# Normalisations moved from VectorE to ScalarE, and row shifts in two bf16 parts, in an adaLN transformer layer on one core

## What was changed

The four `tensor_scalar` of each normalisation (subtract the mean, multiply by 1/sigma), on VectorE, become four `activation` of ScalarE (Identity, with `rstd` as scale and an offset as bias). The offset, minus the mean times 1/sigma, is made by GpSimd in one more 128x4 instruction behind the root. On VectorE the four were laid over two slots; on ScalarE they stand together in one slot, that of the first two before. The row maxima are split into two bf16 parts in place of three: two small VectorE instructions and their waits fall away for each group of heads, the transposed tile has 8 rows in place of 12, and each of the DMAs into the packed q writes two rows in place of three.

```diff
             def rsqrt(ready, done, count):
                 pool.wait_ge(ready, count)
-                nc.gpsimd.tensor_tensor(rstd[:, :], vareps[:, :], minus_half[:, :], ALU.pow).then_inc(done, 1)
+                nc.gpsimd.tensor_tensor(rstd[:, :], vareps[:, :], minus_half[:, :], ALU.pow).then_inc(root_ready, 1)
+                roots[1] += 1
+                pool.wait_ge(root_ready, roots[0] + roots[1])
+                nc.gpsimd.tensor_tensor(offset[:, :], moments[:, 0, :], rstd[:, :], ALU.mult).then_inc(done, 1)
...
+            def normalize(src, ready, count, signal, dst=norm):
+                act.wait_ge(ready, count)
+                for t in range(NT):
+                    last = nc.scalar.activation(dst[:, t, 0:P], src[:, t, :], ACT.Identity, scale=rstd[:, t:t + 1],
+                                                bias=offset[:, t:t + 1])
+                last.then_inc(signal, 1)
...
             def linear(row):
+                yield LN_ATTN_AT + LN_SLOTS
+                act.wait_ge(transposed, 3 * row + 1)
+                normalize(bank[:, 6, :].rearrange("p (t n) -> p t n", n=P), rstd_ready, row * LNS + LN_ATTN + 1,
+                          norm_ready)
                 yield T_ATTN_AT + 1
                 copy_T(row, 1, pT, 7, ln_cols[:, 0:1], ln_cols[:, 1:2])
+                yield LN_X1_AT + LN_SLOTS
+                normalize(x1, rstd_ready, row * LNS + LN_X1 + 1, norm_ready)
+                yield LN_H_AT + LN_SLOTS
+                normalize(h, rstd_ready, row * LNS + LN_H + 1, norm_ready)
...
-            def normalize(at, src, rstd_signal, count, signal, dst=norm):
-                dve.wait_ge(rstd_signal, count)
-                for t in range(NT):
-                    if t == 2:
-                        yield at + 1
-                    last = V.tensor_scalar(dst[:, t, 0:P], src[:, t, :], moments[:, 0, t:t + 1], rstd[:, t:t + 1],
-                                           ALU.subtract, ALU.mult)
-                last.then_inc(signal, 1)
...
                 step(V.tensor_copy(shift[:, g, :, :, 0], exact))
                 settle()
-                step(V.tensor_tensor(shift_rest[:, :, :], exact, shift[:, g, :, :, 0], ALU.subtract))
-                settle()
-                step(V.tensor_copy(shift[:, g, :, :, 1], shift_rest[:, :, :]))
-                settle()
-                V.tensor_tensor(shift[:, g, :, :, 2], shift_rest[:, :, :], shift[:, g, :, :, 1], ALU.subtract)\
+                V.tensor_tensor(shift[:, g, :, :, 1], exact, shift[:, g, :, :, 0], ALU.subtract)\
                     .then_inc(shift_ready, 1)
```

More of the change, by code:

```diff
@@ L33 @@
 LNS = 4
-DVE_STEPS = 80
+DVE_STEPS = 72
 LAG_S2 = 16 + 8
@@ L85 @@
 PARTS = 3
+SHIFT_PARTS = 2
 SLICES = 8
@@ L104 @@
 for _name, _n in (("ident", P), ("causal", P), ("blockdiag", P), ("half_mask", HEADS // 2), ("cos", 4 * HD),
-                  ("sin", 4 * HD), ("first_three", 1), ("rank", E), ("ones", P),
+                  ("sin", 4 * HD), ("first_two", 1), ("rank", E), ("ones", P),
                   ("tile_starts", TILES), ("slot_tiles", SLOT_TILES), ("upto", E * E), ("tokens", TILES),
@@ L131, in constants @@
     put("sin", 0.5 * np.concatenate([-np.sin(ang), np.sin(ang)], -1))
-    put("first_three", p % HD < PARTS)
+    put("first_two", p % HD < SHIFT_PARTS)
     put("rank", np.broadcast_to(np.arange(E) - E, (P, E)))
@@ L189, in build @@
         rstd = sb("rstd", [P, NT])
+        offset = sb("offset", [P, NT])
         norm = sb("norm", [P, NT, P])
@@ L232, in build @@
         negmax = sb("negmax", [P, HG, HJ, NT])
-        shift = sb("shift", [P, HG, NT, HJ, PARTS], BF16)
-        shift_rest = sb("shift_rest", [P, NT, HJ])
-        shiftT = sb("shiftT", [PARTS * HJ, 2, S], BF16)
+        shift = sb("shift", [P, HG, NT, HJ, SHIFT_PARTS], BF16)
+        shiftT = sb("shiftT", [SHIFT_PARTS * HJ, 2, S], BF16)
         yT = sb("yT", [P, HG, S])
@@ L302, in build @@
         var_ready = sem("var_ready")
+        root_ready = sem("root_ready")
         rstd_ready = sem("rstd_ready")
@@ L525, in softmax_row @@
                         r = KR * (j % 2) + SLICES - 2
-                        sp.dma_start(q_pairs[r:r + SLICES * (PARTS - 1) + 1:SLICES, g, j, :],
-                                     shiftT[PARTS * j:PARTS * (j + 1), g % 2, :]).then_inc(shift_landed[g % 2], 16)
+                        sp.dma_start(q_pairs[r:r + SLICES * (SHIFT_PARTS - 1) + 1:SLICES, g, j, :],
+                                     shiftT[SHIFT_PARTS * j:SHIFT_PARTS * (j + 1), g % 2, :]).then_inc(shift_landed[g % 2], 16)
                 if has_next:
@@ L594, in pause @@
                 nc.gpsimd.tensor_tensor(pauses[:, k:k + 1], minus_half[:, 0:1], minus_half[:, 1:2], ALU.mult)                    .then_inc(paused[k], 1)
+            roots = [0, 0]
             def rsqrt(ready, done, count):
                 pool.wait_ge(ready, count)
-                nc.gpsimd.tensor_tensor(rstd[:, :], vareps[:, :], minus_half[:, :], ALU.pow).then_inc(done, 1)
+                nc.gpsimd.tensor_tensor(rstd[:, :], vareps[:, :], minus_half[:, :], ALU.pow).then_inc(root_ready, 1)
+                roots[1] += 1
+                pool.wait_ge(root_ready, roots[0] + roots[1])
+                nc.gpsimd.tensor_tensor(offset[:, :], moments[:, 0, :], rstd[:, :], ALU.mult).then_inc(done, 1)
             def query_blocks(row, c):
@@ L699, in _ @@
             softmax_row(None, 1, 2)
+            so_far = roots[1]
             with pool.Fori(1, B - 2) as i:
+                roots[:] = [(i - 1) * (LNS + 1) + so_far, 0]
                 softmax_row(i - 1, i + 1, i + 2)
+                assert roots[1] == LNS + 1, roots
+            roots[:] = [(B - 3) * (LNS + 1) + so_far, 0]
             softmax_row(B - 3, B - 1, None)
@@ L733, in copy_T @@
                 nc.scalar.activation(dst[:, :], bank[:, b, :], ACT.Identity, scale=w, bias=bias).then_inc(hT_ready, 1)
+            def normalize(src, ready, count, signal, dst=norm):
[4 more added lines that the diff above has]
+                last.then_inc(signal, 1)
             def inputs(row):
+                yield LN_X_AT + LN_SLOTS
+                if not is_row(row, 0):
+                    act.wait_ge(transposed, 3 * row)
+                normalize(x, rstd_ready, row * LNS + LN_X + 1, norm_ready)
                 if is_row(row, 0):
@@ L785, in finish @@
                 nc.scalar.activation(pT[:, :], bank[:, 4, :], ACT.Identity).then_inc(pT_ready, 1)
+                yield LN2_AT + LN_SLOTS
+                act.wait_ge(gb_landed, 16 * row + 16)
+                normalize(h_kept, rstd2_ready, row + 1, norm2_ready, rows)
                 yield T2_AT + 1
@@ L812, in softmax_row @@
                             act.wait_ge(shift_landed[g % 2], i * 16 * HJ * 2 + 16 * HJ)
-                        nc.scalar.activation(shiftT[:, g % 2, :], bank[0:PARTS * HJ, 5, :], ACT.Identity)\
+                        nc.scalar.activation(shiftT[:, g % 2, :], bank[0:SHIFT_PARTS * HJ, 5, :], ACT.Identity)\
                             .then_inc(shiftT_ready, 1)
@@ L1094, in shift_rows @@
                 for t in range(NT):
-                    last = mm(tile(bank[0:PARTS * HJ, 5, :], t), shift[:, g, t].rearrange("p j s -> p (j s)"),
+                    last = mm(tile(bank[0:SHIFT_PARTS * HJ, 5, :], t), shift[:, g, t].rearrange("p j s -> p (j s)"),
                               ident_b[:, :], start=True, stop=True)
@@ L1265, in variances @@
                 settle()
-                step(V.tensor_scalar(mean, mean, 0.5, None, ALU.mult))
+                step(V.tensor_scalar(mean, mean, -0.5, None, ALU.mult))
                 step(V.tensor_tensor(diff, diff, diff, ALU.mult))
@@ L1327, in inputs @@
                 dve.wait_ge(x_landed, 16 * row + 16)
-                yield from layer_norm(row, LN_X, x, EPS, *((None, 0) if is_row(row, 0) else (transposed, 3 * row)))
+                if not is_row(row, 0):
+                    dve.wait_ge(norm_ready, row * LNS)
+                yield from variances(LN_X_AT, x, EPS, var_ready)
                 for t in range(NT):
@@ L1364, in linear @@
                 dve.wait_ge(attn_transposed, row + 1)
-                yield from layer_norm(row, LN_ATTN, tiles(6), 4 * EPS, None, 0)
+                yield from variances(LN_ATTN_AT, tiles(6), 4 * EPS, var_ready)
                 yield X1_AT
@@ L1377, in linear @@
                 dve.wait_ge(x1_ready, row + 1)
-                yield from layer_norm(row, LN_X1, x1, EPS, None, 0)
+                yield from variances(LN_X1_AT, x1, EPS, var_ready)
                 yield LN_H_AT
                 dve.wait_ge(h_ready, row + 1)
-                yield from layer_norm(row, LN_H, h, EPS, None, 0)
+                yield from variances(LN_H_AT, h, EPS, var_ready)
             def keys(row, core):
@@ L1420, in finish @@
                 dve.wait_ge(gb_landed, 16 * row + 16)
-                yield from normalize(LN2_AT + LN_SLOTS, h_kept, rstd2_ready, row + 1, norm2_ready, rows)
```

(2 more changed lines are left out.)

## What the kernel has to compute

```python
h = _layernorm(x) * (1 + ca) + sa
# linear attention: q, k = rope(silu(h Wq)), rope(silu(h Wk)); causal q k^T, no softmax;
# out = layernorm(energy v * sigmoid(h Wg1 Wg2)) * ln_w + ln_b, then @ Wo
x = x + ga * attn(h)
h = _layernorm(x) * (1 + cb) + sb
# ffn: h = h + msa(layernorm(h) * ln1_w + ln1_b)      softmax attention, 16 heads of 8
#      h = h + moe(layernorm(h) * ln2_w + ln2_b)      8 experts, argmax routing
x = x + gb * ffn(h)
```

## The kernel as it stood

| | |
|---|---|
| median of 3 runs | 1029.51 us (1028.47 to 1035.77) |
| the profiled execution: its time, its span | 1033.03 us, 1030.7 us |
| PE busy | 791.9 us, 77% |
| DVE busy | 684.1 us, 66% |
| ACT busy | 449.8 us, 44% |
| POOL busy | 285.6 us, 28% |
| chain that ended last | PE 30%, DVE 28%, issue 24%, POOL 8%, ACT 5% |
| lines of the chain | negmax L1492 11%, exps L821 3%, norm L1277 3%, stats L1256 3% |
| one batch in mid-run | the projection L1046 starts at 432.81 us and next at 535.07 us in the chain |

### One profiled run, no edit

One profiled execution on the slowest core, in us unless ns is written; L12 is line 12 of the kernel. 1 busy time (PEld: TensorE's weight loads), 2 busy tenths in 40 slices (PEclk: granted clock), 3 DMA queues, 4 the chain that ended last, 5 costly groups with the idle time before them and its releaser, 6 DMA issues.

```text
span 1030.7 us, 16843 instructions
## 1 busy us (share of the span) xinstructions
PE 791.9 (77%) x4956; PEld 358.4 (35%) x5027; DVE 684.1 (66%) x1812; ACT 449.8 (44%) x866; POOL 285.6 (28%) x285
## 2 busy tenths in 40 slices
PE   4625887788888788878888888778878778835996
PEld 1311332233223322332233223322332232225996
DVE  3454886298838983898388848984888288242453
ACT  1002046704571457145714571457145627613663
POOL 2322202502250234022502341134113111022564
PEclk9866699998999999999998999999989999976999
DMA  4104000300130023001300230023001301064442
GB/s 131 52 18 142 1 2 19 124 21 18 45 123 21 1 59 123 20 8 51 123 21 1 59 123 20 1 59 120 24 2 42 119 25 43 1 203 142 128 124 57
DMA packets 60553, 62.31 MB, mean 60 GB/s; under 512 B 8243, under 2 KB 56136, under 8 KB 60512
## 3 DMA queue, kind: packets, MB, share of 16 engines
q1 hardware_dynamic: 56608, 52.60, 17.5%
q0 software_dynamic: 3328, 8.41, 2.3%
q10 hardware_dynamic: 576, 0.79, 0.2%
HBM read 35.96 MB, written 23.84 MB: 58 GB/s over the span
## 4 chain that ended last, share of the span: by engine, by line
PE 30%; DVE 28%; issue 24%; POOL 8%; ACT 5%; another core or an unknown queue 2%; DMA 1%; POOLq 1%; DVEq 0%; SPq 0%; ACTq 0%
DVE negmax L1492 11%; PE bank L1123 6%; PE bank L902 6%; POOL out L715 3%; PE bank L1081 3%; PE bank L1108 3%; DVE scores_m L1299 3%; DVE norm L1277 3%; ACT exps L821 3%; DVE stats L1256 3%; PE bank L884 2%; PE bank L925 2%; PE bank L954 1%; POOL h L634 1%
## 5 line engine op out<-in xcount | busy, mean ns | idle before, releaser
L821 ACT ACTIVATE exps<-bank 128x512 f32<-128x512 f32 x512 | 293.2, 596 | 244.3 <-PE bank L1108 208.9
L1492 DVE TENSOR_REDUCE negmax<-bank 128x1 f32<-128x512 f32 x512 | 335.4, 682 | 38.7 <-PE bank L1081 20.6
L1081 PE MATMUL bank<-k_packed,q_pairs 128*128 128x512 bf16 x468 | 184.0, 400 | 81.4 <-DVE negmax L1492 76.1
L1108 PE MATMUL bank<-q_pairs,k_packed 128*128 128x512 bf16 x486 | 181.7, 385 | 35.1 <-ACT exps L821 29.2
L599 POOL TENSOR_TENSOR rstd<-vareps,minus_half 128x4 f32<-128x4 f32 x40 | 40.7, 1018 | 500.4 <-DVE vareps L1270 500.4
L1123 PE MATMUL bank<-exps,vones 128*32 128x512 f32 x1024 | 139.0, 616 | 11.8 <-ACT yT L826 11.8
L1081 PEld LDWEIGHTS bank<-k_packed,q_pairs 128*128 128x128 bf16 x512 | 48.3, 97 | 282.1 <-DVE negmax L1492 238.1
L1299 DVE TENSOR_TENSOR scores_m<-bank,table 128x1024 f32<-128x1024 f32 x64 | 77.9, 1221 | 23.3 <-PE bank L902 23.0
L1108 PEld LDWEIGHTS bank<-q_pairs,k_packed 128*128 128x128 bf16 x512 | 49.1, 100 | 113.8 <-ACT exps L821 84.1
L902 PE MATMUL bank<-q_blocks,kT 64*128 64x512 f32 x256 | 77.2, 687 | 4.2 <-POOL q_blocks L607 2.0
L607 POOL TENSOR_TENSOR q_blocks<-qT,table 128x1024 f32<-128x1024 f32 x32 | 59.7, 1896 | 43.0 <-ACT qT L754 43.0
(11 more groups left out here) (168 smaller groups left out, 1034.8 us busy)
## 6 DMA issues: line engine op xcount, KB each, us to landing
k_packed<-packed_rows SPq DMA_DIRECT2D x32, 256.0 KB, 2.7
q_pairs<-packed_rows SPq DMA_DIRECT2D x128, 64.0 KB, 2.4
q_blocks<-slots SPq DMA_DIRECT2D x40, 192.5 KB, 2.5
packed_rows<-parts SPq DMA_DIRECT2D x24, 256.0 KB, 2.9
packed_rows<-parts SPq DMA_DIRECT2D x8, 384.0 KB, 2.6
packed_rows<-parts SPq DMA_DIRECT2D x24, 128.0 KB, 2.8
x<-in_x SPq DMA_DIRECT2D x8, 256.0 KB, 8.0
rows<-modulation SPq DMA_DIRECT2D x8, 256.0 KB, 8.2
```

Of the source, the lines that this page charges most:

```text
L821: nc.scalar.activation(exps[:, w % EXP_RING, j, :], bank[:, 2 + m % 2, :], ACT.Exp, scale=SCALE)\
L1081: mm(bank[:, a % 2, :], tile(q_pairs[:, g, j], t), k_part(g, j), start=True, stop=True)\
L1108: mm(bank[:, 2 + m % 2, :], tile(k_part(g, j), t), q_pairs[:, g, j], start=True, stop=True).then_inc(s2_mm, 1)
L1492: V.tensor_reduce(negmax[:, g, j, t:t + 1], bank[:, a % 2, :], AX, ALU.max, negate=True)\
```

## Measured

Change in run time: +2.7%.

The changed kernel takes 1059.88 us (median of 4 runs, 1059.74 to 1060.2) against 1032.64 us before in the same comparison: a ratio of 1.027, 95% interval 1.0239 to 1.0301. It is 27 us slower.

The account below looks back on a forecast made before the run. VectorE was taken to set the pace where the change acts. 1029.5 us, less 24 over seven overlapped batches, plus 5 in the first batch and tail, gave about 1010 us, with 8 chances in 10 between 994 and 1028 us.

Parts of the forecast that it names:

- a gain of 24 us: Seven overlapped batches: a net 3.4 us saved in each, 24 us in all.
- VectorE sets the pace ... spared 7.9 us per batch: Where the change acts, VectorE (busy 11.57 of 13 us) paces; it is spared 7.9 us per batch, some 7.3 there.
- The split's part: Splits of the row maxima: two steps of about 0.2 us fall away, some 1.7 us per batch over four groups.
- I estimate 0.8 us of new waiting for each of the four blocks: ScalarE's four normalisation blocks between exponentials: 0.8 us of new waiting each, 3.2 us per batch.
- 0.7: Overlapped batches: 0.7 us per batch taken off because TensorE, busy 10.37 of 13 us, leaves no room for all the rest.
- The strongest rival in the prediction: ScalarE's blocks of four delay exponentials, TensorE and maxima: about 1040 us; slower by over 1% was given 0.09.
- The first batch and the tail lie bare, 5 us back: First batch and tail: ScalarE's block about 0.6 us longer, GpSimd's offset about 0.2 us, six times, 5 us lost.
- The fifth normalisation: Slot 22 of a batch: this block comes before the first exponential and costs nothing.

## Review

### Why the prediction was wrong

The prediction was 1010 us, 2% faster; the kernel became 2.7% slower, 1059.88 against 1032.64 us. The main cause has two halves. One, 14.7 us, is the place of VectorE's loop in its program, which the sum did not have. The other, 12.6 us of span with that place put back, is the time that ScalarE's blocks and their waits take, from its exponentials in the overlapped batches and in the open ahead of them. For the seven intervals from one batch's projection to the next, the sum had a gain of 24 us, and a loss of 5 us outside them. Measured, with the loop's place put back, were a loss of 4.7 us in these intervals, a loss of 8.9 us ahead of them and a gain of 1.0 us behind.

- **Half of it was in no term of the sum: the place of VectorE's loop in its program.** The change takes 44 VectorE instructions out ahead of the loop over the batches. Since then VectorE waits 2.3 us for nothing visible at each of the four jumps back to the loop's head, TensorE idles 2.5 us for it and then runs at 0.50 of its clock. An interval with a jump took 109.25 us, the one without 104.59. With 44 idle instructions put back ahead of the loop and all else as changed, the kernel took 1045.2 us and the gaps were gone; with 170 added to the kernel before, it took 1055.5 us and had the same four gaps. The instruction queue q14 moved 0.15 or 0.16 MB in all kernels without gaps and 0.33 MB in both with them. The Trainium skill, page "Runtime: NRT & Kernel Launch", section "Instruction fetch mechanics", describes this: the instruction memory of most engines holds two blocks that are prefetched in sequence, and a jump to a target outside them has to fetch first. The doubled traffic and the two shifts agree. That the gap is this fetch is inferred; which boundary the loop crosses no run here shows, and the page gives no price for the stall, which was 2.26 us here.

- **"VectorE sets the pace ... spared 7.9 us per batch" was too large, and bought less.** Measured in a mid-run batch, VectorE was busy 79.17 us before and 73.11 after, 6.1 us less: times of single pairs were added that overlap with their neighbours. The split's part was right in busy time (1.9 us a batch for 1.7), but made alone it gave 0.25% on the whole (1028.35 us) and 0.6 us in a batch at like clock (105.55 against 106.17 us). A busy share of 11.57 in 13 us fits a stage where VectorE, TensorE and ScalarE hand over to each other tile by tile, not one that only VectorE holds.

- **"I estimate 0.8 us of new waiting for each of the four blocks", 3.2 us a batch, is the mis-sized term of the other half.** A block holds ScalarE 1.65 us (1.50 from PSUM) and, in three of four cases, an idle wait of 0.65 to 0.83 us for GpSimd's root and offset before it, 8.7 us a batch. A part of that fell where ScalarE had idled before; the exponentials behind the blocks came 1.5, 1.5, 1.5 and 1.2 us later, 5.7 us in place of 3.2. With the measured 6.1 and 5.7 us the sum gives, as an estimate, 6.1 - 5.7 - 0.7 = -0.3 us a batch in place of the 3.4 gained; measured, with the loop's place put back, were -0.7. The move alone cost 16.9 us (1045.2 us with it, 1028.35 us without, both with the loop in the old place), and about 2 us in each of the seven intervals of the profiled executions. From these 1045.2 us the kernel fell to 1018.8 us with the blocks halved and the waits kept (one scale and offset used for all four tiles), and to 1021.9 us with the blocks kept and two of the waits of a batch taken away (the true scale and offset left out); of these 23 us, 12.1 were gained ahead of the first interval.

- **The strongest rival in the prediction was near.** It had a block hold back the exponentials for all its 1.8 us and wait for the late offset as well, 2.3 us for each of four in place of 1.4, and came to 1040 us. Block and wait do take 2.2 to 2.5 us of ScalarE in three of four cases. Its working, 4 x 0.9 us less the 1.7 of the splits, makes 1.9 us a batch and not "about 1", so about 1048 us; with the loop's place set aside 1045.2 were measured. But the loss a batch was 0.7 us and not 1.9, and the start lost more than the 5 us, so a part of this agreement is luck.

- **"The first batch and the tail lie bare, 5 us back" was right in size for what it named, and left out as much again.** Up to the first exponential 4.4 us are lost, about 0.9 us for each of five bare normalisations (the offset took 0.20 us, the block 0.5 us more than two pairs). The tail lost nothing. The first overlapped batch lost another 4.8 us (the copy behind its last normalisation stood at 182.10 us before and at 191.32 after, 9.2 us later), where I had counted a gain. The fifth normalisation, ahead of the first exponential, was free as predicted: ScalarE idles 3.3 us before it, and the copy behind it comes 13.0 us after the start of the batch in both kernels where the clock is full.

- **A wait that I had not seen turned out harmless.** VectorE now has to wait for ScalarE's normalisation of h before it overwrites the means that this reads, 12.0 us in 7 waits. With buffers of their own for the normalisation of x the wait was gone and the kernel took 1044.25 us, against 1045.2 with the wait and the loop in the same place.

TensorE's clock took part in the first half. The windows view has it at 0.83 in the 2 us in which TensorE is busy 0.11 us, at 0.50 for the 6 us after; without the gap it stays at 1.00 there. The Trainium skill, page "TensorE: Matmul & The Clock Gate", part 1, says that the clock is half by default and is released by activity; the two levels in the trace agree. The clock also blurs small gains: the kernel before had intervals of 102.3 and of 106.2 us with the same instructions, at a mean clock of 1.00 and of 0.95, a difference larger than what the split or the four blocks are worth in a batch.

### What to carry to other kernels

Busy time moved to an idler engine is not free where that engine runs short instructions that others wait for: both the block's length and its own wait count, less what the engine idled at that place before. Making the blocks shorter and taking waits away both paid here; a later slot, in which the input is ready for that engine, is the obvious next thing and was not run. Compare single batches only at like clock. After any change of the number of instructions, look at the seam of each loop: an "issue" gap at the jump with more traffic on the instruction queue points to the place of the code, not the work, and idle instructions ahead of the loop tell the two apart.

### What I had not expected of the hardware

By my count of the compiled program, a loop of 316 VectorE instructions ran with no gap when it began at instruction 362 and with a gap of 2.3 us at every jump when it began at 318; one of 353 instructions ran with no gap at 362 and with one of 2.3 to 2.4 us at 532. 44 idle instructions thus made a kernel 14.7 us faster. The second was how little four separate 128x128 activations share: four took 1.65 us where one of 128x512 took 0.81 us.
